# Order of relus and feature copies on ScalarE in a two-layer graph network

## The diff under test

In the second layer (`layer` is 1), each step of ScalarE's loop calls `post` (the two relus of block u+2) ahead of `turned` (the copy of block u+3's turned edge features). The first layer keeps its order. The calls ahead of the loop are the same as before.

```diff
--- before.py
+++ after.py
@@ -972,14 +972,24 @@
                                 stages[u](c, c + layer * CHUNKS)
                                 if u == max(stages):
                                     rounds.chunk_done()
-                        v = u + ahead
-                        if not (final and v >= RING):
-                            r = t + v // RING
-                            columns = layer == 0 and v % RING == 0 and not (isinstance(r, int) and r < COL_FROM)
-                            turned(t * RING + v, v % RING, t * RING + (v + layer * BLOCKS), r if columns else None)
-                        v = u + ahead - 1
-                        if not (final and v >= RING):
-                            post(t * RING + v, v % RING, t * RING + (v + layer * BLOCKS))
+                        def turn_next():
+                            v = u + ahead
+                            if not (final and v >= RING):
+                                r = t + v // RING
+                                columns = layer == 0 and v % RING == 0 and not (isinstance(r, int) and r < COL_FROM)
+                                turned(t * RING + v, v % RING, t * RING + (v + layer * BLOCKS), r if columns else None)
+
+                        def post_next():
+                            v = u + ahead - 1
+                            if not (final and v >= RING):
+                                post(t * RING + v, v % RING, t * RING + (v + layer * BLOCKS))
+
+                        if layer:
+                            post_next()
+                            turn_next()
+                        else:
+                            turn_next()
+                            post_next()
                         if u == ROW_U and not final:
                             single.issue(table, layer, t + 1, 0)
                         if u == ROW_U + 1 and not final:
```

## The computation

```python
# layer 0: 32 features per edge
msg = relu(x[src] + edge_attr_32 @ We + be)
h = x + segment_sum(msg, dst)
h = relu(h @ W1 + b1) @ W2 + b2
x = layernorm(x + relu(batchnorm(h)))
# layer 1: 17 features per edge
w = relu(edge_attr_17 @ W1.T + b1) @ W2.T + b2
agg = segment_sum(w * x[src], dst)
x = layernorm(x + relu(x @ Ws.T + bs + agg @ Wn.T + bn))
```

## Baseline

| what | value |
|---|---|
| time, median of 3 runs | 3896.26 us (3887.43 to 3896.31) |
| the profiled execution's own time | 3878.29 us |
| its span | 3876.4 us |
| granted TensorE clock, mean of the span | 0.748 |
| busy: TensorE matmuls | 2626.9 us (68%) |
| busy: VectorE | 1652.1 us (43%) |
| busy: ScalarE | 783.0 us (20%) |
| busy: GpSimd | 2868.7 us (74%) |
| second layer, 2100 to 3800 us: TensorE / VectorE / ScalarE / GpSimd busy | 1347.47 / 507.59 / 305.96 / 1275.95 us |
| first gather of the second layer begins | 1933.88 us |
| last gather begins | 3853.55 us |

### One profiled run, no edit

One profiled execution on the slowest core, in us unless ns is written; L12 is line 12 of the kernel. 1 busy time (PEld: TensorE's weight loads), 2 busy tenths in 40 slices (PEclk: granted clock), 3 DMA queues, 4 the chain that ended last, 5 costly groups with the idle time before them and its releaser, 6 DMA issues.

```text
span 3876.4 us, 95581 instructions
## 1 busy us (share of the span) xinstructions
PE 2626.9 (68%) x15238; PEld 2187.7 (56%) x15239; DVE 1652.1 (43%) x8195; ACT 783.0 (20%) x2130; POOL 2868.7 (74%) x3085
## 2 busy tenths in 40 slices
PE   4655555555555565565478778887878787878787
PEld 3433343343333343343377777777777777777776
DVE  3355565555556565565522332323233322232233
ACT  2212121211212122121611211111111111111111
POOL 7777777777777777777477777777777777777775
PEclk8877777777778777777557776777677777777777
DMA  4322222222222222222322222222222222222221
GB/s 107 72 55 56 56 55 55 56 56 56 55 55 56 55 56 57 55 55 52 112 47 51 52 54 54 52 50 54 52 50 52 54 54 52 52 54 54 51 53 44
DMA packets 207889, 219.84 MB, mean 57 GB/s; under 512 B 96554, under 2 KB 159328, under 8 KB 207624
## 3 DMA queue, kind: packets, MB, share of 16 engines
q0 software_dynamic: 95808, 147.35, 18.1%
q1 hardware_dynamic: 100840, 68.05, 6.3%
q10 hardware_dynamic: 10976, 2.13, 0.3%
HBM read 207.61 MB, written 9.60 MB: 56 GB/s over the span
## 4 chain that ended last, share of the span: by engine, by line
PE 29%; issue 20%; POOL 12%; ACTq 12%; DVE 9%; DVEq 8%; SPq 3%; ACT 3%; DMA 2%; POOLq 0%
POOL g L640 12%; PE bank L738 10%; ACTq L403 9%; PE bank L749 9%; PE bank L760 8%; DVEq L416 5%; DVE xgT L419 5%; ACTq L401 2%; SPq L403 2%; DMA g<-in_x_dram,idx 2%; ACT hT L1026 1%; DVE g L1241 1%; PE bank L719 1%; DVEq L361 1%; PE bank L806 1%
## 5 line engine op out<-in xcount | busy, mean ns | idle before, releaser
L640 POOL DMA_INDIRECT g<-x_rows,idx x1519 | 1437.1, 946 | 486.7 <-issue 477.2
L640 POOL DMA_INDIRECT g<-in_x_dram,idx x1475 | 1397.1, 947 | 456.8 <-issue 441.6
L760 PEld LDWEIGHTS bank<-onehot,g 128*96 128x96 f32 x6272 | 835.6, 222 | 117.1 <-issue 110.5
L760 PE MATMUL bank<-onehot,g 128*96 128x96 f32 x6272 | 828.1, 304 | 4.5 <-issue 4.5
L749 PE MATMUL bank<-V_s,hT 97*128 97x96 f32 x3136 | 496.9, 324 | 361.8 <-ACT hT L1026 194.9
L419 DVE COPY xgT<-spare 96x4 uint8 x4928 | 546.6, 198 | 444.5 <-issue 444.1
L749 PEld LDWEIGHTS bank<-V_s,hT 97*128 97x128 f32 x3136 | 464.4, 234 | 431.3 <-issue 259.0
L728 PE MATMUL bank<-be_rows,pick 128*128 128x384 bf16 x392 | 172.9, 441 | 687.1 <-DVE g L1241 514.9
L738 PE MATMUL bank<-eaT,V_pad 68*96 68x128 f32 x3136 | 541.1, 346 | 4.5 <-ACT eaT L922 4.5
L922 ACT COPY eaT<-bank 128x256 f32<-128x256 f32 (+1 forms) x392 | 146.0, 372 | 1954.8 <-PE bank L719 1175.9
L738 PEld LDWEIGHTS bank<-eaT,V_pad 68*96 68x96 f32 x3136 | 505.8, 221 | 4.9 <-ACT eaT L922 4.9
(11 more groups left out here) (111 smaller groups left out, 1103.9 us busy)
## 6 DMA issues: line engine op xcount, KB each, us to landing
gx<-in_x_dram SPq DMA_DIRECT2D x3528, 0.4 KB
gx<-x_rows SPq DMA_DIRECT2D x3528, 0.4 KB
gx<-in_x_dram ACTq DMA_DIRECT2D x2744, 0.4 KB
gx<-x_rows ACTq DMA_DIRECT2D x2744, 0.4 KB
ea<-in_edge_attr_dram SPq DMA_DIRECT2D x196, 128.0 KB
g<-x_rows,idx POOLq DMA_INDIRECT x1519
g<-in_x_dram,idx POOLq DMA_INDIRECT x1475
ea<-in_edge_attr_dram SPq DMA_DIRECT2D x196, 68.0 KB
```

What stands on the lines that cost most here:

```text
L640: nc.gpsimd.indirect_dma_start(out=g[:, u, j * D:(j + 1) * D], out_offset=None, in_=table[:, :], in_offset=bass.IndirectOffsetOnAxis(ap=id ...
L760: last = nc.tensor.matmul(ps_agg[0:D, 0:WINDOW], g[:, u, j * D:(j + 1) * D], of[:, j, :], start=(j == 0), stop=(j == TILES - 1))
```

## Timing with the edit

New time over old: 0.9893, so faster.

The kernel after takes 3856.96 us (median; 3851.09 to 3867.69) against 3896.28 us before (3887.43 to 3918.84): ratio 0.9893, interval 0.9846 to 0.9941. The profiled execution of after took 3859.51 us, its span is 3857.7 us; that of before, 3878.29 us, was 18 us quicker than its own median, so the two traces show only 18.7 us of the difference. Over 25 further runs on one chip the kernel before spread from 3866.94 to 3914.47 us.

A forecast was written before the change was run, and what follows sets the result against it. It took GpSimd's gathers to bound the second layer; 5 us of waits in steady work, 2 us at the layer's start and 2 us after the last gather gave 3896 - 9 = 3887 us, 3874 to 3899 in 8 of 10 cases.

The forecast's parts named there:

- the gathers set the pace: Second layer, GpSimd: gathers spaced about 1.25 us fill nearly the whole stretch, 1701.6 of 1700 us, and bound it.
- about 11 us for free buffers: GpSimd's gathers, 2100 to 3800 us: estimated idle left beyond 0.30 us before each gather; 20 us over the layer.
- 5 us as regained in steady work: Second layer, steady work: about 5 us of GpSimd's waits would be saved.
- The bound on the gain: GpSimd's waits for a free buffer, estimated at 20 us over the second layer.
- TensorE's wait for hT: Second layer, TensorE's next product: its wait, 175.4 us in the stretch, should nearly vanish as relus run beside the aggregation.
- the single rows would start 1.26 us earlier: ScalarE's single-row transfers that follow a relu would start about 1.26 us earlier; VectorE waits 250.0 us for these rows.
- the end would gain 2 us after the last gather: End of the second layer: 2 us saved after the last gather, because the last single rows land earlier.
- The way to a slower kernel: TensorE idles longer, sixteen products take 3.73 instead of 1.76 us; about 2 us a round, 3990 us; slower: chance 0.07.

## Afterwards

### Why the prediction was wrong

The prediction said that GpSimd's gathers bound the second layer, that the swap therefore shortens a chain which the end hardly sees, and that 9 us would be gained: 3887 us. Measured were 3857 us, 39 us less than before.

**The step that failed is the first, that the gathers set the pace.** With one gather of 1.25 us per round left out in the old order, 61 us of GpSimd's work, the kernel took 3894.34 us, ratio 0.9999 to the kernel before. In the new order the same cut gave 3837.65 us. So the main cause of the gain is this: before, a chain that runs once per round through the single rows (one tile's source rows, which ScalarE and SyncE fetch one by one), TensorE and ScalarE paced the second layer, and the swap made it about 57 us shorter (3894 to 3838 us by the medians, with the gathers out of the way). After the swap the gathers pace the layer and stop the gain at 39 us: GpSimd gathers almost without a break for 1902.6 us, and the join (where VectorE multiplies TensorE's second product with the gathered rows), which waited 0.6 us for these before, waits 457.8 us for them between 2100 and 3800 us.

The reading behind it was at fault: GpSimd waited only about 11 us for free buffers in 1700 us (its longer gaps in the trace hold 12 us), and that was taken for a bottleneck. It only means that the two rates were within a per cent or two of each other. Four buffers let the faster side run ahead, and who was ahead could be read from the join: it waited 0.6 us for them in 1700 us, so they were nearly always there first. Of GpSimd's waits the prediction counted 5 us as regained in steady work; between the two traces the stretch of the gathers became 18.0 us shorter. The Trainium skill, in "Perfetto Trace Analysis", section "Identifying the Most-Contended Engine", would optimize the engine of the highest occupancy first; here that is GpSimd (74% of the span), and the run with fewer gathers disagrees, at a ratio of 0.9999. The measurement decides: occupancy named the second limit.

**The bound on the gain was taken from one execution.** The profiled one took 3878.29 us, and its 20 us of GpSimd's waits were taken for all that could be gained. The median of before is 3896 us, and 25 runs spread over 48 us, the quickest at a granted clock of 0.745 and the slowest at 0.734; the profiled one had 0.748. The old order with eight of ScalarE's single rows left out per round, which the gathers pace, spread over 7 us in 10 runs. The two traces differ by 18.7 us of span, of which 18.0 us lie in the gathers' stretch; the other 20 us are the distance of the two executions from their medians, 18 us before and 2.6 us after.

**That TensorE's wait for hT, which the relus write, would nearly vanish** was wrong in size: between 2100 and 3800 us it fell from 175.4 to 130.4 us. It is met a third as often, but the relus now stand behind ScalarE's issuing of single rows, where they wait up to 9.0 us.

**That the single rows would start 1.26 us earlier** was wrong too: they start about 0.36 us earlier after the turning of the edge features (2.26 to 1.91 us, medians). In one step of before, ScalarE's look-up of the addresses (line 401) starts at 3007.54, and the rows at 3009.07; the relus ran until 3008.46. The chain of waits shows the look-up as far as the relus' end:

```profile
3007.54 0.92 ACTq L401
...
3009.07 0.45 ACTq L403
```

The look-up of 20 addresses takes 1.43 us in either order (median), and the first row goes out 0.09 us after its end. So the rows hang on when ScalarE comes to the look-up: 0.61 us after the start of the copy before, and 0.26 us after the change. These 0.35 us, in which ScalarE's queue passes on the two relus, are the whole head start; the 1.26 us of the relus themselves ran beside the look-up. By the Trainium skill, "Perfetto Trace Analysis", section "DVE / Act Engine Instruction (TENSOR_ADD, Activation, etc)", a sequencer can go on to the next instruction once it has pushed one into the wait queue; the trace agrees, with 0.92 us of the look-up under the relus.

The head start comes in two of the three parts of a round; the second part follows 2.44 us behind the first one's issuing in either order (one gather left out). An estimate: 0.36 us, twice in 49 rounds, is 35 us. That the start of the rows lies on the pacing chain, the runs show. With the addresses looked up ahead of the copy and the relus still behind it, so that the rows start about 1.5 us earlier, the kernel (one gather per round left out) took 3817 us instead of 3894 us. With the same gather left out, the relus first and the rows held by a wait for a further copy, it took 4048 us. With eight of ScalarE's 56 rows left out per round, the old order took 3856 us. How the 57 us divide is not settled. With the same gather left out, the relus first and two more relus behind the copy, which took back half of the rows' head start, the kernel took 3848 us: 46 of the 57 us were left, which speaks for the earlier hT. And with the gather left out the swap went with a granted clock of 0.77 instead of 0.73 and 1.8 us less of TensorE's time per round; no run separates this from the rest.

**That the end would gain 2 us after the last gather** did not come: from its end to the end of the span it took 21.9 us before and 22.2 us after.

**The way to a slower kernel, more blocks at TensorE's slow rate,** did not come either: the granted clock between 2100 and 3800 us was 0.75 before and 0.74 after.

### What to carry to other kernels

An engine that is nearly always at work need not be the bottleneck: here its consumer hardly ever waited for what it makes. Look at what the consumer waits for, and where both sides are within a per cent or two, reckon with the other chain as the pace. Work that an engine issues, such as transfers and the look-up of their addresses, belongs to the chain as its busy time does; where a chain passes through it several times per round, tenths of a microsecond ahead of the issue can count. Before a bound on the gain is read from a trace, hold the profiled execution's time and granted clock against those of other runs.

### What was not expected of the hardware

Single-row transfers cost ScalarE about 0.32 us each (6.38 us for 20). The look-up of their addresses took a median of 1.43 us for 20 of them and 1.20 us for 16, but 1.85 us for 19 and 1.63 us for 15, so that one row fewer made a part start 0.42 us later. The look-up runs beside activations that are already on their way. Further work of ScalarE ahead of the look-up therefore delayed the rows by little: a copy of 1.05 us by about 0.1 us, two relus of 1.33 us together by 0.17 us. Where ScalarE had to wait for the end of a 0.51 us copy before the look-up, the first row came 1.87 us behind that end (3012.33 to 3014.20); in the kernel after, it came 1.42 us after the end of the copy (3020.21 to 3021.63), as the look-up had begun before that end.
